# Packing block numbers in two words, and moving two one-hots ahead of a running sum, in a graph network kernel

## The edit

In the build, the first running sum of a round now comes behind the first two one-hots of the round, and each of the next ones one pair of one-hots later. In the d pass, a step's six block numbers (five bits each) stood in one word; now they stand in two: word k of a step holds one source block in its low five bits, a destination block in the next five, and another source block above them. A source block is then one register operation, where three of four took two, and eight words are loaded for four steps, where it was four. The words are made once, with fewer operations.

```diff
-        words = sb("words", [1, 4 * P + STEPS_D], i32)
+        words = sb("words", [1, 4 * P + 2 * STEPS_D], i32)
...
-            return load(eng, dwords, i * 4, 4, 2 ** 30 - 1)
-        def block_of(word, at):
-            return nc.s_assert_within((word >> (5 * at)) & 31, 0, NB - 1, ...)
+            return load(eng, dwords, i * 8, 8, 2 ** (TOP + 5) - 1)
+        def block_number(field):
+            return nc.s_assert_within(field, 0, NB - 1, ...)
+        def src_block(words, k):
+            return block_number(words[k // 2] >> TOP if k % 2 else words[k // 2] & 31)
+        def dst_block(words, pair):
+            return block_number((words[pair] >> 5) & 31)
...
-            link(V.scalar_tensor_tensor(out=wt_tmp[0], in0=sb4[:, :, 3], scalar=32.0, in1=sb4[:, :, 2], op0=ALU.mult, op1=ALU.add))
...
+            for k in range(2):
+                link(V.scalar_tensor_tensor(out=dw[:, LAG:LAG + MT, k], in0=sb4[:, :, 2 * k + 1], scalar=float(2 ** TOP), in1=sb4[:, :, 2 * k],
+                                            op0=ALU.mult, op1=ALU.add))
+            for k in range(2):
+                link(V.scalar_tensor_tensor(out=dw[:, 1:1 + MR, k], in0=pair2[:, :, k], scalar=32.0, in1=dw[:, 1:1 + MR, k],
+                                            op0=ALU.mult, op1=ALU.add))
...
-                running(0)
                 if n is not None:
                     wait_count(dve, S("bl_mm"), (n - 1) * 2 if not isinstance(n, int) or n > 1 else 0)
-                for k in range(1, 4):
-                    hot(b_oS, slm, 2 * k - 2)
-                    hot(b_oS, slm, 2 * k - 1)
+                for k in range(3):
+                    hot(b_oS, slm, 2 * k)
+                    hot(b_oS, slm, 2 * k + 1)
                     running(k)
                 hot(b_oS, slm, 6)
                 hot(b_oD, dlm, 0)
-                running(4)
+                running(3)
                 hot(b_oD, dlm, 1)
                 hot(b_oD, dlm, 2)
+                running(4)
...
-                        sb = block_of(held[0][b], k)
+                        sb = src_block(held[0][b * 2:b * 2 + 2], k)
...
-                    dbs = [block_of(held[0][b], H + k) for k in range(2)]
+                    dbs = [dst_block(held[0][b * 2:b * 2 + 2], k) for k in range(2)]
```

More of the change, by code:

```diff
@@ L45 @@
 STEPS_D = (MT + LAG + 3) // 4 * 4
+TOP = 10
 TRASH = 8
@@ L348, in build @@
         tab = RW[D:D + 1, 0:3 * NT].bitcast(i32)
-        pairs, dwords = words[:, 0:4 * P], words[:, 4 * P:4 * P + STEPS_D]
-        wt_tmp = [WK[0:1, k * MT:(k + 1) * MT] for k in range(3)]
+        pairs, dwords = words[:, 0:4 * P], words[:, 4 * P:4 * P + 2 * STEPS_D]
         fill = F[:, 0:RC * P * 4].bitcast(i32)
@@ L472, in block_words @@
         def block_words(eng, i):
-            return load(eng, dwords, i * 4, 4, 2 ** 30 - 1)
-        def block_of(word, at):
-            return nc.s_assert_within((word >> (5 * at)) & 31, 0, NB - 1, skip_runtime_bounds_check_because="fields of a word of blocks")
+            return load(eng, dwords, i * 8, 8, 2 ** (TOP + 5) - 1)
+        def block_number(field):
+            return nc.s_assert_within(field, 0, NB - 1, skip_runtime_bounds_check_because="fields of a word of blocks")
+        def src_block(words, k):
+            return block_number(words[k // 2] >> TOP if k % 2 else words[k // 2] & 31)
+        def dst_block(words, pair):
+            return block_number((words[pair] >> 5) & 31)
         def tile_rows(eng, half, i, held, lag):
@@ L1048, in _ @@
             sb4 = tab[:, 2 * NT:3 * NT].rearrange("o (n k) -> o n k", k=H)
-            link(V.scalar_tensor_tensor(out=wt_tmp[0], in0=sb4[:, :, 3], scalar=32.0, in1=sb4[:, :, 2], op0=ALU.mult, op1=ALU.add))
-            link(V.scalar_tensor_tensor(out=wt_tmp[1], in0=wt_tmp[0], scalar=32.0, in1=sb4[:, :, 1], op0=ALU.mult, op1=ALU.add))
-            low, high = (WK[0:1, (3 + k) * MT:(4 + k) * MT].bitcast(i32) for k in range(2))
-            link(V.scalar_tensor_tensor(out=low, in0=wt_tmp[1], scalar=32.0, in1=sb4[:, :, 0], op0=ALU.mult, op1=ALU.add))
+            pair2 = pairs.rearrange("o (n k) -> o n k", k=2)[:, 0:MR, :]
+            dw = dwords.rearrange("o (n k) -> o n k", k=2)
             link(V.memset(dwords, 0))
[L1054 to L1058, removed]
+            for k in range(2):
[4 more added lines that the diff above has]
+                                            op0=ALU.mult, op1=ALU.add))
             rt4 = tab[:, NT:2 * NT].rearrange("o (n k) -> o n k", k=H)
```

## What the kernel has to compute

```python
# layer 0: mean over the edges of each relation
num = segment_sum(where(mask[:, None], x[src], 0.0), dst, N)
out = out + (num / maximum(cnt, 1.0)[:, None]) @ W[r]
# layer 1: sums over edges, the last of them by source
s   = segment_sum(h, rows_dom, n)
msg = segment_sum(s[src_e], dst_e, n)
h2  = relu(bn(concat([h, msg[rows_dom]], -1) @ W_gconv + b_gconv))
agg = segment_sum(h2, rows_src, n)
# layers 2 and 3: segment_sum(x[src], dst) and segment_sum(x[dst], src)
```

## Baseline

| what | us |
|---|---|
| time, median of three runs | 5693.53 |
| lowest and highest of the three | 5691.5, 5698.89 |
| the profiled execution's own time | 5691.79 |
| its span in the trace | 5690.3 |
| VectorE busy | 3726.6 (65%) |
| TensorE busy, matmuls | 3619.5 (64%) |
| GpSimd busy | 2816.0 (49%) |
| ScalarE busy | 965.5 (17%) |
| build, 1310 to 2540: VectorE busy, TensorE busy | 1165.36, 652.85 |
| d pass with rows, 4300 to 4500: TensorE busy, VectorE busy | 159.20, 154.86 |
| d pass, scatters alone, 4700 to 4980: TensorE busy, VectorE busy | 220.10, 134.67 |

### One profiled run, no edit

The page is one execution under the profiler, slowest core; times in us unless marked ns, Lnnn a source line. Parts: engine busy times, 40 slices in busy tenths (PEclk is TensorE's granted clock), DMA queues, the critical chain, the costliest instruction groups (busy, mean ns, idle before and its releaser), DMA issues.

```text
span 5690.3 us, 125144 instructions
## 1 busy us (share of the span) xinstructions
PE 3619.5 (64%) x25880; PEld 2385.7 (42%) x25881; DVE 3726.6 (65%) x15359; ACT 965.5 (17%) x2597; POOL 2816.0 (49%) x3351
## 2 busy tenths in 40 slices
PE   3655555564555555557717777768587787868877
PEld 1443344333444444443215555542355554423322
DVE  8866666669999999985625555542677775452233
ACT  2000000011111111110002222220355551000000
POOL 0677777756666666663777777740233330000000
PEclk9999999999999999998856777768899995579998
DMA  1111111144444444465628888887377775549776
GB/s 42 31 33 30 30 34 30 30 118 108 117 118 117 118 117 118 117 106 162 198 78 257 260 259 263 260 187 306 114 218 221 221 221 128 122 180 394 318 316 265
DMA packets 903703, 904.80 MB, mean 159 GB/s; under 512 B 336882, under 2 KB 805874, under 8 KB 903089
## 3 DMA queue, kind: packets, MB, share of 16 engines
q1 hardware_dynamic: 589452, 684.90, 38.2%
q0 software_dynamic: 92464, 100.07, 8.4%
q10 hardware_dynamic: 221664, 118.33, 7.1%
HBM read 644.83 MB, written 257.98 MB: 159 GB/s over the span
## 4 chain that ended last, share of the span: by engine, by line
PE 23%; DVE 20%; DMA 19%; POOL 17%; issue 16%; ACTq 2%; ACT 2%; DVEq 2%; SPq 0%; POOLq 0%
POOL slots L556 13%; DMA h_d<-WK 10%; DVE WK L1093 6%; PE ps L1859 5%; PE ps L2014 5%; DMA WK<-A_sd 5%; DVE WK L1088 3%; POOL F L602 3%; PE ps L1772 3%; DMA WK<-A_ds 2%; PE ps L1808 2%; PE ps L2028 1%; PE ps L2026 1%; DVE WK L1070 1%; PE ps L1739 1%
## 5 line engine op out<-in xcount | busy, mean ns | idle before, releaser
L602 POOL DMA_INDIRECT F<-p_d,srci x832 | 826.0, 993 | 221.9 <-issue 190.8
L556 POOL DMA_INDIRECT slots<-small x782 | 809.9, 1036 | 231.6 <-issue 231.6
L593 POOL DMA_INDIRECT F<-y_d,NR x832 | 805.4, 968 | 222.4 <-issue 191.5
L1859 PE MATMUL ps<-WK,xb 128*128 128x512 bf16 (+3 forms) x2100 | 515.1, 373 | 86.3 <-DMA WK<-A_sd 38.8
L1088 DVE SCALAR_TENSOR_TENSOR WK<-WK,ps 128x128 f32<-128x128 f32 x1407 | 481.8, 342 | 65.8 <-PE ps L1772 59.9
L1791 PE MATMUL ps<-WK 128*128 128x64 f32 x1664 | 408.6, 428 | 141.7 <-issue 99.9
L1715 PE MATMUL ps<-WK 25*128 25x25 f32 x1564 | 342.4, 384 | 236.6 <-DVE WK L906 236.6
L1772 PE MATMUL ps<-WK 128*128 128x128 bf16 x1407 | 185.8, 310 | 445.2 <-DVE WK L1093 445.2
L2014 PE MATMUL ps<-F,WK 128*128 128x64 bf16 x4224 | 401.0, 216 | 100.8 <-DVE WK L1070 38.3
L1715 PEld LDWEIGHTS ps<-WK 25*128 25x128 f32 x1564 | 336.9, 327 | 261.7 <-DVE WK L906 134.7
L1791 PEld LDWEIGHTS ps<-WK 128*128 128x128 f32 x1664 | 370.5, 328 | 164.1 <-issue 163.9
(11 more groups left out here) (388 smaller groups left out, 7515.8 us busy)
## 6 DMA issues: line engine op xcount, KB each, us to landing
WK<-A_sd SPq DMA_DIRECT2D x125, 832.0 KB, 7.8
WK<-A_sd SPq DMA_DIRECT2D x125, 768.0 KB, 7.7
WK<-dlrow_d SPq DMA_DIRECT2D x624, 128.0 KB, 3.2
A_sd<-WK SPq DMA_DIRECT2D x804, 64.0 KB
WK<-A_ds SPq DMA_DIRECT2D x50, 832.0 KB, 7.8
h_d<-WK ACTq DMA_DIRECT2D x208, 192.0 KB
WK<-h_d SPq DMA_DIRECT2D x208, 192.0 KB, 3.8
g_d<-WK POOLq DMA_DIRECT2D x208, 192.0 KB
```

The lines of the kernel that those rows point to most:

```text
L556: nc.gpsimd.indirect_dma_start(out=slots, out_offset=bass.IndirectOffsetOnAxis(ap=idx[0:lanes, b, k:k + 1], axis=0), in_=rec[0:lanes, b, k ...
L593: nc.gpsimd.indirect_dma_start(out=l_y[:, n % 4, k, :], out_offset=None, in_=table, in_offset=bass.IndirectOffsetOnAxis(ap=yidx[:, n * H + ...
L602: nc.gpsimd.indirect_dma_start(out=pgr[:, n % 3, k, :], out_offset=None, in_=p_d, in_offset=bass.IndirectOffsetOnAxis(ap=srci[:, n * H + k ...
L1859: last = nc.tensor.matmul(ps[0:rows, c, 0:c_w], lhs, rows_in[:, j % 5, c_at - at:c_at - at + c_w], start=begin, stop=end)
```

## Measured

New time over old: 0.9862, so faster.

The kernel after takes 5612.43 us in the median (5607.37 to 5624.47, 4 runs), the kernel before 5692.51 us (5686.73 to 5698.89, 4 runs): ratio 0.9862, 95% interval 0.9843 to 0.9882, so 80 us less. The profiled execution took 5609.88 us with a span of 5608.4 us, against 5690.3 us.

The account below looks back on a forecast made before the run. VectorE was taken to set the build's pace, busy 1165 of 1230 us. Build -56, rows -10, scatters alone +5 and making the words -2 sum to -63 us, so 5630 us, with 5606 to 5658 us in 8 of 10 cases.

Parts of the forecast that it names:

- The build, forecast -56 us: Build: two one-hots ahead of a round's first sum cover VectorE's wait for TensorE's counts; 0.28 us a round, 200 rounds.
- the gain of a round: Build: 0.28 us a round of VectorE's 0.30 us stand, a little coming back as the first one-hot's address arithmetic lies open.
- Making the words, forecast -1 to -2 us: Making the block-number words was to save 1 to 2 us; the sum counts it as -2 us.
- The d pass with rows, forecast -10 us: D pass with rows: fewer register operations on TensorE's sequencer gain some 0.1 us a step in 104 steps.
- two of four steps hang on TensorE: D pass with rows: two of four steps hang on ScalarE's chain; only the other two profit, some 0.1 us each.
- The scatters alone, forecast +5 us: D pass, scatters alone: fewer register operations gain nothing; the longer load of words costs perhaps 0.15 us, 36 times.
- matmuls run back to back within a step: Scatters alone: no issue gaps between a step's matmuls, so dropping register operations there gains nothing.
- only 0.10 us of issue stands between steps: Scatters alone: this issue lies ahead of the first group, which already had one operation, so nothing is gained.
- three register operations fewer a step: D pass: the change drops three register operations a step from TensorE's sequencer.
- The longer load of words, the +5 us of that same term: Scatters alone: load lies open once in four steps; four more words cost perhaps 0.15 us, 36 times, +5 us.
- The way to the other side, 5710 us by later sums and longer loads: Stores or sum chain hold VectorE 0.4 us a round, long loads cost 0.4 us in 88 turns: about 5710 us.

## Review

### Why the time fell, and where the prediction was right or wrong

The change is two gains that do not touch each other. The larger is in the build: VectorE sets the pace there and stood 0.30 us a round in front of its first running sum, until TensorE had the counts; two one-hots that need no count now fill this time. With the new order alone the kernel was 41 us faster (ratio 0.9928), and the sums took 1193.5 us for 1237.5. The smaller is in the steps of the d pass that only scatter: TensorE's matmuls waited there for its own sequencer, which did register operations ahead of each three of them; five fewer a step (two plain ones for twelve matmuls where it had been seven) made this part 35.6 us shorter. With the two words alone the kernel was 30 us faster (ratio 0.9949).

Forecast were 5630 us; 5612 us came, within the range. That it came within the range is partly luck: the gain of 35.6 us in the scatters was forecast as a loss of 5 us, and the gains of the build and of the rows were forecast too large by some 15 us, which took part of it back. With the scatters' miss alone the time would have been about 5590 us, below the lowest of the range (5606 us).

- **The build, forecast -56 us: right in its mechanism, a little too large.** The sums fell by 48.4 us. The first sum of a round starts 0.45 to 0.47 us behind the start of the round's last instruction whether none, one or two one-hots stand ahead of it; the sums take 1237.5, 1208.5 and 1189.1 to 1193.5 us. What was mis-sized is the gain of a round, taken as 0.28 us: over the 196 rounds with a wait it was 0.25 us (48.4 / 196). The wait itself is gone, as forecast; but the pair behind the first sum now takes 0.37 us to the next sum (1904.86 to 1905.23), where such a pair took 0.32 us before. Why was not tested.
- **Making the words, forecast -1 to -2 us: right.** From the start of the last operation ahead of it to the start of the first behind it, VectorE took 4.97 us before (1291.69 to 1296.66) and 3.79 us after (1290.46 to 1294.25), 1.2 us less. The first sum starts 2.3 us earlier, but it also started 1.9 us earlier in the kernel with the new order alone, so that start does not measure it.
- **The d pass with rows, forecast -10 us: about nothing came** (-2.2 us, and +4.0 us with the two words alone). The step that failed was that two of four steps hang on TensorE and so profit from each operation that its sequencer drops. After the change its waits in front of the products of the rows grew, of the weight loads for ScalarE from 81.7 to 136.7 us, of the matmuls for VectorE from 73.0 to 119.5 us. The time that its sequencer saved was spent in front of ScalarE and VectorE, whose ring (ScalarE's copy of the products, two additions of VectorE, ScalarE's bfloat16 part of the sum, two load issues of ScalarE, and the next copy) takes 2.84 us where TensorE is not in it. TensorE's lines held about 50% of the chain of waits there before and 9% after, and the stage took as long: this fits a second ring of almost the same length behind the first, which is read from the chain and not shown by a run. With a third of the scatters left out the rows took 681.3 us, no less (at a granted clock of 0.92, where it was 0.97). With ScalarE's two load issues moved behind its copy they took 792.7 us, as another copy that TensorE's products need then came late; so no run here shows what a shorter ring would bring.
- **The scatters alone, forecast +5 us: wrong, -35.6 us came.** The failed step was that matmuls run back to back within a step, and that nothing is gained where only 0.10 us of issue stands between steps. It also counted three register operations fewer a step, where the records show five: a shift without a mask is no operation of its own any more. In the kernel before, the chain of waits showed twelve matmuls as one piece (first line). That piece had the sequencer's gaps in it: a matmul lasts 0.24 us and the next begins before it ends, so no idle time shows. The timeline in narrow windows has the first two groups of three, 0.32 us apart (second and third line):

```profile
4863.15 1.29 PE ps L2014 x12
...
4863.15 0.34 PE L2014 MATMUL ps<-F,WK 128*128 128x64 bf16 x3
...
4863.47 0.34 PE L2014 MATMUL ps<-F,WK 128*128 128x64 bf16 x3
...
L2014 PEldq ALU_OP  x2464: 32/36/36, 4088.2 to 4983.7; - x190
L2014 PEldq FUSED_REGOPS  x1408: 46/46/51, 4088.3 to 4983.8; - x176
```

Within a group the matmuls start within 0.10 us (4863.15, 4863.19, 4863.25), and the next group starts 0.22 us after the last of them. The last two lines count the register operations, 7 plain and 4 fused for twelve matmuls. With 2 plain and 4 fused, twelve matmuls take 0.88 to 0.92 us, at the same granted clock (0.50 in both). A kernel with the two words but the old number of operations took 272.6 us in this stage, against 230.2 us with the new number: it is their number, not the layout.
- **The longer load of words, the +5 us of that same term: right in size where TensorE sets the pace.** Loading eight words takes 592 ns in the median where four took 330 ns, and the kernel with the old number of operations was 6.1 us slower there than the kernel before, 7.5 us as a whole. In the kernel after SyncE sets the pace there, and what the longer load costs in it was not measured.
- **The way to the other side, 5710 us by later sums and longer loads, did not come.** VectorE waited 5.2 us in all for stores of its sums, where it had been 4.7 us.

Why the scatters alone did not fall further: their steps went from 1.67 to 1.44 us (266.5 and 230.9 us over the 160 steps that are left when the rows end), while SyncE needs 5.62 us for the loads of four steps, 1.405 us a step. This is the time from one of its loads of block offsets to the next:

```profile
4790.90 0.52 SPq L464
...
4796.52 0.53 SPq L464
```

Eight issues of 0.33 us stand between, with register work around each. The chain of waits has moved to SyncE: 57% of it in a stretch of 12 us is the line that issues the loads. Between 4690 and 4890 the list of waits has no row for SyncE, where in the kernel before it had waited 33.2 us for TensorE's scatters (4740 to 4970). With a third of the matmuls left out, and all register operations kept, the stage took 230.7 us, the same. A kernel with a shorter turn of SyncE was not run. The Trainium skill, Perfetto Trace Analysis, section What "DMA-bound" means, counts a kernel as DMA-bound also where the issuing engine's sequencer track is solid with DMA slices, and puts that window down to descriptor generation and not to data movement. The trace agrees in part: the transfers moved 138 GB/s there and 221 GB/s in the stage with rows, so their rate was hardly the limit; but the eight issues fill only 2.66 of the 5.62 us (8 times 0.333), so the track is not solid with them.

### What to carry to other kernels

Where an engine waits for another at the same place of each round, put work there that needs no result of the other; the gain is the work that fits in, and a list of waits can leave out the last tenth of a microsecond, which the timeline shows. Before register operations on TensorE's sequencer are called hidden, look at the starts of single matmuls: durations that overlap cover gaps between them, and a merged piece of the chain looks back to back when it isn't. Ask of a stage which ring is next: the same saving of operations was worth 36 us where TensorE's sequence set the pace, and about nothing where a ring of two other engines was almost as long.

### What the runs showed of the hardware

- On TensorE's sequencer, loads of four and of eight words from on-chip memory took 330 ns (kernel before) and 592 ns (kernel after) in the median of the scatters alone, so 66 ns for each word more.
- A plain register operation shows as 32 to 36 ns, a fused one as 46 ns, and as up to 98 ns in the kernel after, where a shift is folded into it. In the kernel before, two plain and one fused between two matmuls (36 + 36 + 46 = 118 ns by the rows) stretched the distance of their starts from about 0.05 to 0.22 us: in that step they cost more than their rows show.
- In the scatters alone of the kernel after, a step with two thirds of the matmuls took as long as a whole one (230.7 and 230.9 us for the stage). SyncE, for which the list of waits has no row there, took 5.62 us for the loads of four steps: eight issues of 0.33 us, one load of block offsets of 0.52 us, and what stands between them.
